# Input transposition by one product after a recurrent scan, and the place of the second batch's work

**Trace summary.** The page is one execution under the profiler, slowest core; times in us unless marked ns, Lnnn a source line. Parts: engine busy times, 40 slices in busy tenths (PEclk is TensorE's granted clock), DMA queues, the critical chain, the costliest instruction groups (busy, mean ns, idle before and its releaser), DMA issues.

```text
span 625.2 us, 10254 instructions
## 1 busy us (share of the span) xinstructions
PE 531.3 (85%) x3840; PEld 278.2 (44%) x3856; DVE 307.8 (49%) x810; ACT 266.2 (43%) x578; POOL 123.9 (20%) x123
## 2 busy tenths in 40 slices
PE   4899888999898777999999999759878899499884
PEld 3565543346355333555555556425424334144332
DVE  4746489966376522000000001736567894587772
ACT  1246546564634362333333331335605557046553
POOL 9314501011110108800000000125721001010000
PEclk9999999999968798999999997769969999679997
DMA  5711310000220200000000000320141010200000
GB/s 139 305 49 41 80 53 25 2 3 2 77 51 8 69 2 1 1 1 0 1 2 0 1 1 3 95 59 3 18 84 21 17 19 2 42 2 22 6 10 10
DMA packets 41482, 20.77 MB, mean 33 GB/s; under 512 B 19464, under 2 KB 40521, under 8 KB 41290
## 3 DMA queue, kind: packets, MB, share of 16 engines
q1 hardware_dynamic: 38560, 15.43, 10.2%
q10 hardware_dynamic: 2872, 4.68, 2.1%
HBM read 6.54 MB, written 0.79 MB: 12 GB/s over the span
## 4 chain that ended last, share of the span: by engine, by line
PE 53%; DVE 22%; issue 7%; DMA 7%; ACT 5%; SPq 4%; POOL 1%; DVEq 0%; ACTq 0%; POOLq 0%
PE st_ps L917 13%; DVE rowmax L1259 13%; PE st_ps L929 9%; PE st_ps L872 7%; PE ring L836 5%; PE o_ps L909 5%; SPq L732 3%; DMA q_pack<-qp 2%; PE ring L813 2%; ACT probs_e L1092 2%; PE ring L988 2%; DMA q_pack<-shift_t 2%; PE ring L999 1%; PE ring L819 1%; DMA z_scratch<-attn 1%
## 5 line engine op out<-in xcount | busy, mean ns | idle before, releaser
L1259 DVE TENSOR_REDUCE rowmax<-ring 128x1 f32<-128x512 f32 (+1 forms) x288 | 183.5, 684 | 39.5 <-PE ring L836 29.6
L1092 ACT ACTIVATE probs_e<-st_ps 128x1024 f32<-128x1024 f32 x144 | 144.8, 1024 | 96.2 <-PE st_ps L872 80.2
L917 PE MATMUL st_ps<-dist_sb,idb_sb 128*128 128x512 bf16 x252 | 97.7, 394 | 0.1
L836 PE MATMUL ring<-k_odd,q_pack 96*128 96x256 bf16 (+1 forms) x224 | 67.2, 360 | 23.4 <-DMA q_pack<-qp 6.5
L1205 ACT ACTIVATE w_sb<-st_ps 64x2 f32<-64x2 f32 x255 | 42.2, 165 | 92.1 <-PE st_ps L929 92.1
L929 PEld LDWEIGHTS st_ps<-w_sb 64*64 64x64 f32 x508 | 47.7, 131 | 59.2 <-ACT w_sb L1205 59.2
L929 PE MATMUL st_ps<-w_sb 64*64 64x2 f32 x508 | 69.4, 204 | 4.2 <-ACT w_sb L1205 4.2
L1439 DVE TENSOR_TENSOR w_sb<-w_sb 64x512 f32<-64x512 f32 x1 | 0.7, 684 | 135.4 <-ACT w_sb L1205 135.4
L1478 POOL TENSOR_TENSOR rs<-ve,half 128x2 f32<-128x2 f32 x20 | 14.1, 706 | 261.8 <-DVE ve L1330 196.9
L872 PE MATMUL st_ps<-q_pack,k_odd 128*128 128x256 bf16 x320 | 56.9, 294 | 7.7 <-DMA q_pack<-shift_t 5.4
L836 PE MATMUL ring<-k_even,q_pack 96*128 96x512 bf16 x128 | 48.3, 407 | 6.8 <-DMA q_pack<-qp 3.7
(11 more groups left out here) (186 smaller groups left out, 636.1 us busy)
## 6 DMA issues: line engine op xcount, KB each, us to landing
q_pack<-qp SPq DMA_DIRECT2D x72, 64.0 KB, 2.0
k_even<-kp SPq DMA_DIRECT2D x24, 128.0 KB
k_odd<-kp SPq DMA_DIRECT2D x24, 128.0 KB, 2.4
w_sb<-in_w ACTq DMA_DIRECT2D x1, 2048.0 KB
k_odd<-kp SPq DMA_DIRECT2D x18, 64.0 KB
tok_sb<-in_toks ACTq DMA_DIRECT2D x1, 832.0 KB, 7.7
q_pack<-shift_t SPq DMA_DIRECT2D x36, 4.0 KB
ctxT_sb<-in_ctx_t SPq DMA_DIRECT2D x1, 512.0 KB, 5.8
```

The source lines that it names most:

```text
L836: last = nc.tensor.matmul(to, q_rows(u, 0, rows_n)[:, h * T + qt * 128:h * T + (qt + 1) * 128], k_rows(u, 0, rows_n)[:, h * n_keys:(h + 1) ...
L917: nc.tensor.matmul(st_ps[1][:, 0:512], idb_sb[:, :], dist_sb[:, :, :].rearrange("p t k -> p (t k)"), start=True, stop=True)
L1092: nc.scalar.activation(probs_e[n % 3][:, :], st_ps[n % 2][:, :], ACT.Exp, scale=exp_scale(STEPS[n][0])).then_inc(exp_done, 1)
L1259: nc.vector.tensor_reduce(rowmax[gi % 2][:, qt, j0:j0 + n], src[:, :].rearrange("p (h k) -> p h k", h=n), AX_X, ALU.max)\
```

**Timings so far.**

| | before |
|---|---|
| median of 3 runs | 632.18 us |
| the runs | 630.32, 632.18, 713.67 us |
| profiled execution, its time / its span | 627.04 us / 625.2 us |
| busy, share of the span: TensorE (PE) / VectorE (DVE) / ScalarE (ACT) / GpSimd (POOL) | 85% / 49% / 43% / 20% |
| chain that ended last, by engine | PE 53%, DVE 22%, issue 7%, DMA 7%, ACT 5%, SyncE's queue 4% |
| granted TensorE clock, mean | 0.929 |
| granted clock, 260 to 379 us / 379 to 399 us / 399 to 420 us / 420 to 445 us | 1.00 / 0.74 / 0.61 / 0.99 |
| TensorE busy in the same stretches | 115.65 / 16.58 / 12.76 / 22.61 us |

**Reference program.**

```python
U = (xn @ W_in.T + b_in) @ Bmat
def step(s, u_t):
    s = silu(s @ A.T) + u_t                    # state of 64, 256 tokens, one after the other
    return s, s
_, states = scan(step, zeros, U.transpose(1, 0, 2))
x = residual + einsum('tbs,sh->bth', states, Cmat) + mod[:, None, :]
...
# third layer: self-attention SA2 (16 heads of 8, scores / 16, probabilities masked by an
# upper triangle after the softmax), then cross-attention CA2 over the context, then an MLP
q, k, v = heads(x @ wq + bq), heads(x @ wk + bk), heads(x @ wv + bv)
a = softmax(q @ k.T / 16) * triu
x = layernorm(x + merge(a @ v))
...
# fourth layer: cross-attention CA3 over a normalised context
```

**Change tried.** The recurrence's result reaches X in two additions. Ahead of and beside it, `pre` adds to X the modulation row and the output product of the recurrence's inputs UT, and `preT` transposes that X. Behind it, `xT` is one product of `cmat` with the state term G straight in transposed form, added to the transposed X; the token form (`ssm`) follows on its own. Batch 1's `pre`, `qproj`, `kproj`, `vproj`, both `ssm` and CA3's context norm (`cnorm` 10) are ordered behind SA2.0's second step, `vproj` 6 behind the fourth score product. `kload` 6 is issued from ScalarE's queue, and both SA2 key writes go part by part; `kload` 10 and 11 are ordered behind `zload` 6 and 7. ScalarE loads the Silu table early and the Exp table at the end of the recurrence. There are more filler products ahead of the recurrence.

```diff
-WARM_UP = (8, 3, 2, 1)
+WARM_UP = (14, 3, 2, 1)
+FIRST_BURST = 10
...
-    line([("kload", 11)], ("maskprep",), last_values(7))
+    line([("kload", 11)], ("maskprep",), last_values(7), ("zload", 7))
...
+    underway = ("step", STEP_AT[(GROUP_AT[(6, 0)], 1)])
+    line([("cnorm", 10)], underway)
+    line([("kload", 10)], ("zload", 6))
     for b in range(B):
-        line([("ssm", b), ("xT", b), ("qproj", 2 * SA2 + b), ("qsplit", 2 * SA2 + b), ("qload", 2 * SA2 + b)], ("scan",))
-    line([("cnorm", 10)], ("scan",))
+        line([("pre", b), ("preT", b), ("xT", b)], ("uproj", 4 + b), ("mod2",))
+        line([("xT", b), ("qproj", 2 * SA2 + b), ("qsplit", 2 * SA2 + b), ("qload", 2 * SA2 + b)], ("scan",))
+        line([("ssm", b)], ("xT", b), underway)
+        line([("zadd", 2 * SA2 + b)], ("ssm", b))
+    line([("scan",)], ("preT", 0))
+    line([("pre", 1)], ("scan",), underway)
+    line([("vproj", 6)], ("scores", GROUP_AT[(6, 0)], 3))
+    for kind in ("qproj", "kproj", "vproj"):
+        line([(kind, 7)], underway)
...
+        kp_self = [w_sb[:, at:at + PARTS * T // 2].bitcast(BF16).rearrange("p (n t) -> p n t", n=PARTS) for at in (W_COLS["q1"][0], W_COLS["w3"][0])]
...
                 nc.tensor.matmul(scan_ps, W("at", S_STATE), UT[:, :, :].rearrange("p t b -> p (t b)"),
                                  start=True, stop=False, skip_group_check=True).then_inc(scan_pre, 1)
+                keep_clock(FIRST_BURST)
...
                 elif kind == "xT":
-                    taken(pe, ("ssm", item[1]))
-                    turn(item, X[item[1]])
+                    b = item[1]
+                    if b == 0:
+                        pe.wait_ge(first_state, 1)
+                        pe.wait_ge(scan_g, T - 1)
+                    dst = claim(pe, item)
+                    nc.tensor.matmul(dst[:, 0:T], W("cmat", S_STATE), G[:, :, b], start=True, stop=True).then_inc(full(item), 1)
...
-                elif kind == "ssm":
+                elif kind == "pre":
                     b = item[1]
-                    pe.wait_ge(states_done, 1)
+                    taken(pe, ("mod2",))
+                    taken(pe, ("uproj", 2 * CA1 + b))
                     dst = claim(pe, item)
                     for qt in range(QT):
                         to = dst[:, qt * 128:(qt + 1) * 128]
                         nc.tensor.matmul(to, ones_row[:, :], modrow[:, b, :], start=True, stop=False)
-                        last = nc.tensor.matmul(to, G[:, qt * 128:(qt + 1) * 128, b], W("cmat", S_STATE), start=False, stop=True)
+                        last = nc.tensor.matmul(to, UT[:, qt * 128:(qt + 1) * 128, b], W("cmat", S_STATE), start=False, stop=True)
+                    last.then_inc(full(item), 1)
+                elif kind == "preT":
+                    taken(pe, ("pre", item[1]))
+                    turn(item, X[item[1]])
+                elif kind == "ssm":
+                    b = item[1]
+                    dst = claim(pe, item)
+                    for qt in range(QT):
+                        last = nc.tensor.matmul(dst[:, qt * 128:(qt + 1) * 128], G[:, qt * 128:(qt + 1) * 128, b], W("cmat", S_STATE), start=True, stop=True)
                     last.then_inc(full(item), 1)
...
+                elif item == ("kload", 6):
+
+                    act.wait_ge(late_cleared, 2)
+                    for part in range(PARTS):
+                        if part < 2:
+                            act.wait_ge(k_parts[0], 2 + part + 1)
+                        else:
+                            act.wait_ge(keys_split, KSPLITS.index(6) + 1)
+                        for n in range(TERMS):
+                            if K_TERM[n] == part:
+                                act.dma_start(k_term(6, n).rearrange("p (h t) -> p h t", t=T), key_parts(6)[:, part, :]).then_inc(k_landed[6], 16)
...
+                elif item == ("warm", 0):
+                    nc.scalar.activation(spare[:, :], col_sb[:, 0:1], ACT.Silu)
...
                         nc.scalar.activation(G[:, t, :], scan_ps[:, (t - 1) * B:t * B], ACT.Silu).then_inc(scan_g, 1)
+                    nc.scalar.activation(spare[:, :], col_sb[:, 0:1], ACT.Exp)
...
+                elif kind == "preT":
+                    src = filled(dve, item)
+                    nc.vector.tensor_copy(XT[item[1]][:, :], src[:, 0:T]).then_inc(free(item), 1)
+                elif kind == "xT":
+                    src = filled(dve, item)
+                    taken(dve, ("preT", item[1]))
+                    nc.vector.tensor_tensor(XT[item[1]][:, :], src[:, 0:T], XT[item[1]][:, :], ALU.add).then_inc(free(item), 1)
...
-                    own(nc.vector.memset(G[:, 0, :], 0.0))
-                    after_own()
-                    dve.wait_ge(scan_g, T - 1)
-                    nc.vector.tensor_tensor(G[:, :, :], G[:, :, :], UT[:, :, :], ALU.add).then_inc(states_done, 1)
+                    nc.vector.memset(G[:, 0, :], 0.0).then_inc(first_state, 1)
```

More of the change, by code:

```diff
@@ L201, in parts @@
         "kproj": [("PE", 0.5 * wide), ("ACT", 0.4 * wide if wide == 1 else 1.2)], "ksplit": [("DVE", 1.5) if kind == "ksplit" and layer_of(item) in (SA0, SA2) else ("POOL", 1.3)], "krest": [("POOL", 1.3), ("ACT", 0.7)],
-        "kload": [("ACT" if item == ("kload", 0) else "SP", 3.9), ("DMA", 2.2)],
+        "kload": [("ACT" if item in (("kload", 0), ("kload", 6)) else "SP", 3.9), ("DMA", 2.2)],
         "vproj": [("PE", 0.6 * wide), ("ACT", 0.4 * wide)],
@@ L205, in parts @@
         "relu": [("PE", 0.5), ("ACT", 0.5)], "win": [("PE", 0.5), ("ACT", 0.5)], "uproj": [("PE", 0.5), ("ACT", 0.5)],
-        "ssm": [("PE", 0.7), ("DVE", 0.5)], "xT": [("PE", 0.3), ("ACT", 0.5)],
+        "ssm": [("PE", 0.7), ("DVE", 0.5)], "xT": [("PE", 0.5), ("DVE", 0.5)], "pre": [("PE", 1.0), ("DVE", 0.5)], "preT": [("PE", 0.4), ("DVE", 0.5)],
         "ctxstats": [("DVE", 2.8), ("POOL", 3.5)], "cnorm": [("POOL", 4.0)], "cT": [("PE", 0.5), ("ACT", 0.7)],
@@ L329 @@
 IN_RING = {"scores", "shift", "finish", "attnT", "oproj", "nT", "qproj", "kproj", "vproj", "glu", "ffout", "relu",
-           "win", "uproj", "ssm", "xT", "cT", "mod1", "mod2", "flag"}
+           "win", "uproj", "ssm", "xT", "cT", "mod1", "mod2", "flag", "pre", "preT"}
 FIRST = {"inputs": 3.0, "step": 0.03, "values": -0.6, "shift": 1.24, "finish": 0.5, "drain": 0.5, "triangle": -0.6, "scores": 0.0}
@@ L537, in build_program @@
         G = w_sb[0:S_STATE, 1536:1536 + T * B].rearrange("p (t b) -> p t b", b=B)
+        kp_self = [w_sb[:, at:at + PARTS * T // 2].bitcast(BF16).rearrange("p (n t) -> p n t", n=PARTS) for at in (W_COLS["q1"][0], W_COLS["w3"][0])]
+        spare = sb("spare", [128, 1])
         ring = [stack.enter_context(nc.psum_tensor(f"ring{k}", [128, 512], F32)) for k in range(RING)]
@@ L591, in build_program @@
         scan_g = sem("scan_g")
-        states_done = sem("states_done")
+        first_state = sem("first_state")
         out_landed = sem("out_landed")
@@ L655, in free, with key_parts @@
             return bank_free[BANK[key][0]]
+        def key_parts(u):
+            return kp_self[UNITS[u][1]] if UNITS[u][0] == SA2 else kp[KSPLITS.index(u) % 2]
         def landings(u):
@@ L661, in keys_free @@
         def keys_free(e, i):
-            if i >= 2:
+            if i >= 2 and UNITS[KSPLITS[i]][0] != SA2:
                 e.wait_ge(k_landed[KSPLITS[i - 2]], landings(KSPLITS[i - 2]))
@@ L736, in _ @@
                         sp.dma_start(q_rows(u, MASK_ROW, MASK_ROW + 1), ones[0:1, 0:16 * T]).then_inc(q_landed[u], 16)
+                elif item == ("kload", 7):
+                    sp.wait_ge(late_cleared, 2)
+                    for part in range(PARTS):
+                        if part < 2:
+                            sp.wait_ge(k_parts[1], 2 + part + 1)
+                        else:
+                            sp.wait_ge(keys_split, KSPLITS.index(7) + 1)
+                        for n in range(TERMS):
+                            if K_TERM[n] == part:
+                                sp.dma_start(k_term(7, n).rearrange("p (h t) -> p h t", t=T), key_parts(7)[:, part, :]).then_inc(k_landed[7], 16)
                 elif item == ("kload", 1):
@@ L748, in _ @@
                                 sp.dma_start(k_term(1, n).rearrange("p (h t) -> p h t", t=T), kp[KSPLITS.index(1) % 2][:, part, 0:T]).then_inc(k_landed[1], 16)
-                elif kind == "kload" and item != ("kload", 0):
+                elif kind == "kload" and item not in (("kload", 0), ("kload", 6)):
                     u = item[1]
@@ L759, in _ @@
                         sp.wait_ge(keys_cleared, b + 1)
-                    if layer == SA2:
-                        sp.wait_ge(late_cleared, 2)
                     if layer == CA2:
@@ L771, in _ @@
                         sp.dma_start(k_term(u, n)[:, 0:HEADS[layer] * n_keys].rearrange("p (h t) -> p h t", t=n_keys),
-                                     kp[KSPLITS.index(u) % 2][:, K_TERM[n], 0:n_keys]).then_inc(k_landed[u], 16)
```

(24 more changed lines are left out.)

**Estimate beforehand.** The prediction took the kernel around the change to be bound by a serial chain on an otherwise idle core. Its terms, -9.5 -3.5 -3.5 +3 +1.5 = -12, gave 620 us; it predicted 619 us, range 610 to 629.

**After the run.** The kernel now needs 1.1% more time.

| | before | after |
|---|---|---|
| median | 631.25 us (4 runs) | 638.30 us (4 runs) |
| the runs | 632.18, 630.32, 713.67, 628.59 | 639.64, 636.96, 639.68, 633.89 us |
| ratio to before, 95% interval | | 1.0112 [1.0069, 1.0155] |
| profiled execution: time / span | 627.04 / 625.2 us | 639.64 / 637.8 us |
| granted clock, mean | 0.929 | 0.914 |

The kernel became 1.1% slower.

What follows compares the result with a forecast made beforehand.

Steps and rivals of the forecast that it cites:

- The exit: From the recurrence's end to SA2.0's first scores: a shorter path, scores at about 389 to 390, -9.5 us.
- The second group's shift: SA2.0's second group's score shift, behind late key writes on SyncE's queue: 3.5 of 4.83 us idle come back, -3.5 us.
- Batch 1's products: TensorE work of some 5 us now among SA2.0's steps, rows sharing SyncE's queue with shifts; holes take part, +3 us.
- The strongest rival: Batch 1's projections and row issues delay SA2.0's shifts: no faster than 628 us; within 2% 0.42, slower 0.06.
- The late store: SA2.1's store leaves up to 4.6 us sooner with CA3.1's keys behind the second reload; counted as -3.5 us.
- The fillers: Ten products ahead of the recurrence, at 394 ns each, minus a table load saved: about +1.5 us.

**Why the prediction was wrong.**

**The main cause.** The kernel was forecast at 619 us and took 638.3 (ratio 1.011), because the second batch's products were placed ahead of the first batch's third attention step in TensorE's list. The exit from the recurrence, from its end to the first score product, did get 8.55 us shorter, and at the third step nothing of it was left: 36.00 us behind the recurrence's end before and after. Two runs that only moved this work (and the next context norm with it) show it. Put into TensorE's wait for batch 0's rows, the kernel took 628.9 us, ratio 0.999 [0.997, 1.002] against 1.011 [1.007, 1.016] as changed. Put behind the fourth step it took 629.4 us, ratio 1.003, and the third step came 24.61 us behind the recurrence's end. The Trainium skill's page "TensorE: Matmul & The Clock Gate", in "Step-by-step: what each phase is for", says that matmuls stay in program order and only weight loads are pulled ahead. By that page the third step can't pass the products in front of it; the trace agrees, 14.4 us from 408.14 to 422.57.

**The exit, forecast at -9.5 us: right.** It measured -8.55 us: one product and one addition in place of two sums and transpositions, key and query rows from two queues. The query rows left 3.13 us behind the recurrence's end, as forecast (3), and took 7.50 us from there to the scores, not 5.8. One reading in it doesn't hold: the query rows were said to wait on SyncE's queue behind the key rows. In the kernel before, those were all issued at 393.02 and the query's first split ended only at 393.08, so the late place of the query's projection on TensorE held the rows as long.

**The second group's shift, forecast at -3.5 us: nothing in this kernel, about 3 us once the way is free.** The shift was sent 21.75 us behind the recurrence's end instead of 31.40, and the 4.8 us wait for it vanished from TensorE's list of waits, but the product that needed it stood behind other work. With that work behind the fourth step, the third step followed the first score by 13.86 us instead of 16.82.

**Batch 1's products, forecast at +3 us: the step that failed.** The prediction said that they would sit among SA2.0's steps and that holes would take part of 5 us. They sat almost in one block, from 408.14 to 422.57, and held the third step 11.39 us (36.00 against 24.61 us with the same work behind the fourth step); against the two runs with the work elsewhere the kernel lost 0.8 and 1.2% by the ratios, 5 and 7.5 us, and behind the recurrence's end the single traces differ by 10.4 and 8.5 us. The block ran at a granted clock of 0.50: the same four products took 1.22 us there and 0.73 us behind the fourth step, and 5 us is too little at the low clock. The kernel before had run these products at a low clock too (0.74 from 379 to 399 us), which the prediction didn't carry over. How much of the loss is the place and how much the clock isn't separated, as both moves changed both, and filling the wait ahead with 36 other products didn't keep the clock up (0.58). The longest hole, 8.20 us of TensorE's wait for batch 0's rows, was left empty by the ordering; put there, the work overran it, and the first score came 4.1 us later.

**The strongest rival, named in a sentence, was near.** It said that batch 1's projections and row issues would delay SA2.0's shifts so that the second step's idle merely moved later, and put the time at no faster than 628 us; the outcomes on that side had chances of 0.42 and 0.06. The gain was lost at that step, but not by the shifts, which left SyncE within 0.03 us of being written (408.30 and 408.32, 415.61 and 415.64), and not as idle time: TensorE was busy 19.68 of 21 us.

**The late store, forecast at -3.5 us: the wait went, and it was worth nothing.** SA2.1's store no longer waited for the queue (0.44 us behind its data instead of 4.93), but its data came later, and it left 83.24 us behind the recurrence's end instead of 84.51. With batch 1's work in the wait it left at 75.24 us, 9 us sooner than before, and from CA2.0's first exponential to the end that run took 156.2 us, no less than before (154.2). With that work behind the fourth step it left at 84.52 us, and the same stretch took 153.8. So the end doesn't follow the store in these traces.

**The fillers, forecast at +1.5 us: about right, by luck in the working.** Ten products at 394 ns less a table load of 1.28 us are 2.7 us, not 1.5; but 394 ns is the mean of fillers that mostly wait, and the ten took 2.33 us. With the old filler counts put back the second step of the recurrence followed the first after 0.52 us instead of 2.46, and the later steps took 0.528 us against 0.529. The longer warm-up gave 0.45 to 1.8 us back ahead of the first step, so that 0.1 to 1.5 us remain, 1.5 in the profile of the changed kernel. Not counted at all were the 1.5 us of batch 0's new product and transposition among CA1.1's last steps, on the path there. The recurrence ended 6.8 us later in that profile; beside these two terms of 1.5, 2.7 us of it come from a lower granted clock near 43 and 132 us, and 1.1 us stand with the old filler counts too or inside the recurrence. The 2 us that the changed kernel takes longer behind CA2.0's start aren't traced to a cause; with the work behind the fourth step they are gone.

With the block moved into the wait, the part behind the recurrence is 2.7 us shorter than before, and the part ahead of it 4.2 us longer, 1.4 of that from the stretch near 132 us; with the block behind the fourth step it is 4.6 us shorter and 5.2 us longer. So what the change shortens is nearly cancelled in front, and no arrangement tried here was measurably faster than the kernel before.

**What to carry to other kernels.**

Work that is taken off a chain has to be put where its engine waits. An engine that works off one list can fill a wait only with work that stands ahead of it in the list: look up the longest wait in the trace after the change, not before, and place the work there, or behind the steps that others wait for. A wait that disappears from the list of waits may have been filled by work that delays the same instruction; compare when that instruction starts, counted from a common event. And size moved work at the clock that the rows show for the stretch it moves to.

**What the runs showed of the hardware.**

- Ten products of 128x512 between the first two steps of the recurrence left the later steps at 0.529 us, against 0.528 us without them.
- 36 products in the wait for batch 0's rows took 7.93 us and held TensorE busy until 0.63 us before the first score. The granted clock from 399 to 420 us was still 0.58, with single products of 1.22 us from 409.48, behind a wait of 0.79 us at 409.18.
- The Silu table's load took 1.28 us in both places (from 244.27 before, from 238.65 after), and the activation behind it started 0.02 us later. The Trainium skill's page "ScalarE: Activation LUTs", in "What ACT_TABLE_LOAD costs", gives 1283 ns for the load; the trace agrees.
- The five changed kernels, the same program up to 130 us and beyond, ran up to 2.7 us apart in single profiled executions, in steps at two places, 43 and 132 us, where the granted clock was 0.79 to 0.84 instead of 1.00; a ledger of two traces needs a third one to tell such steps from the change.
